# A convolution's skips folded into a table of taps, and GpSimd's work in another order

## The diff under test

The 16 rows of taps are loaded as a table, VectorE adds the skip to each row's tap zero, and the table is stored to DRAM; the Toeplitz matrices of heads 4 to 15 are then read from it as overlapping rows of 256 elements, each partition one element further on. Heads 0 to 3 come from the input as before, with the skip added by GpSimd. For this the context's rows are laid in reverse order on the host, and the diagonal is turned. GpSimd makes the first chunk's products too, makes all of the first half's products before its first sum, and takes other pairs to sum (8 instead of 7). The low parts go by chunks of 128 columns: two chunks before the last two sums, four after them. TensorE first runs 40 transposes that nothing reads. Gains are made behind the loop, and row stores are issued ahead of weight loads.

```diff
-        on_pool = (2, 4, 6, 8, 10, 12, 14)
+        on_pool = (1, 5, 7, 8, 9, 10, 13, 15)
...
+            sp.dma_start(taps_sb, taps).then_inc(in_taps, 16)
+            sp.dma_start(taps_skip, skip[0:1].rearrange("o h -> h o")).then_inc(in_taps, 16)
             sp.dma_start(toep[:, 0:2], ker[:, 0:2]).then_inc(in_toep[0], 16)
             sp.dma_start(toep[:, 2:QH], ker[:, 2:QH]).then_inc(in_toep[1], 16)
             sp.dma_start(ctxT[:, 0, 1:], ctx[0, :, 1:]).then_inc(in_ctx[1], 16)
+            sp.dma_start(x_sb[:, QB:B], x[:, QB:B]).then_inc(in_x[2], 16)
+            sp.wait_ge(taps_ready, 1)
+            sp.dma_start(t_dram, taps_sb).then_inc(taps_stored, 16)
+            sp.wait_ge(taps_stored, 16)
             for n in range(1, HC):
-                sp.dma_start(toep[:, n * QH:(n + 1) * QH], ker[:, n * QH:(n + 1) * QH]).then_inc(in_toep[n + 1], 16)
-            sp.dma_start(x_sb[:, QB:B], x[:, QB:B]).then_inc(in_x[2], 16)
+                sp.dma_start(toep[:, n * QH:(n + 1) * QH], bass.AP(
+                    tensor=t_dram.tensor, offset=t_dram.offset + n * QH * (P + L) + 1,
+                    ap=[[1, P], [P + L, QH], [1, L]])).then_inc(in_toep[n + 1], 16)
             sp.dma_start(ctxT[:, 1], ctx[1]).then_inc(in_ctx[2], 16)
...
-            sp.wait_ge(split_lo, 4)
-            w_load(sp, 0)
-            w_load(sp, 1)
...
             z_store(0)
+            sp.wait_ge(split_lo, 2 * CH - 1)
+            w_load(sp, 0)
+            w_load(sp, 1)
+            z_store(1)
             sp.wait_ge(unit_done, LAST)
             w_load(sp, 6)
-            z_store(1)
...
-            def low_part(i):
+            def low_part(v):
                 pool.wait_ge(split_hi, 1)
-                c, n = divmod(i, 2)
-                f = slice(n * FS, (n + 1) * FS)
-                nc.gpsimd.tensor_tensor(sgu[1][:, c, f], sgu_raw[:, c, f], sgu[0][:, c, f].bitcast(F32),
-                                        ALU.subtract).then_inc(split_lo, 1)
+                m = rows_of(v)
+                starts = (v * P, FS + FS % P + v * P) if m == P else (v * P,)
+                for f0 in starts:
+                    f = slice(f0, f0 + (P if m == P else 2 * m))
+                    nc.gpsimd.tensor_tensor(sgu[1][:, :, f], sgu_raw[:, :, f], sgu[0][:, :, f].bitcast(F32),
+                                            ALU.subtract).then_inc(split_lo, 1)
...
+            pairs(0, 0, (0, 1, 2))
             add_skip(0)
+            pairs(0, 1, (0,))
             add_skip(1)
-            pool.wait_ge(kv0_ready, 3)
-            for hc in range(1, HC):
-                pairs(0, hc, (0, 1, 2))
-                add_skip(hc + 1)
-            pool.wait_ge(skip_added, HC + 1)
-            sum_units(2)
-            sum_units(4)
+            pairs(0, 1, (1, 2))
+            pairs(0, 2, (0, 1, 2))
+            pairs(0, 3, (0, 1, 2))
+            sum_units(1)
+            pool.wait_ge(skip_added, 2)
             pairs(1, 0, (0, 1, 2))
-            sum_units(6)
             pairs(1, 1, (0, 1, 2))
+            sum_units(5)
+            sum_units(7)
+            pairs(1, 2, (0, 1, 2))
             sum_units(8)
-            pairs(1, 2, (0, 1, 2))
+            sum_units(9)
+            pairs(1, 3, (0, 1, 2))
             sum_units(10)
-            pairs(1, 3, (0, 1, 2))
             low_part(0)
             low_part(1)
-            sum_units(12)
-            low_part(2)
-            low_part(3)
-            sum_units(14)
+            sum_units(13)
+            sum_units(15)
             count_choices(0)
+            for v in range(2, CH):
+                low_part(v)
...
+            dve.wait_ge(in_taps, 32)
+            V.tensor_tensor(taps_sb[:, P:P + 1], taps_sb[:, P:P + 1], taps_skip, ALU.add).then_inc(taps_ready, 1)
             q_scales(0)
             normalise()
-            dve.wait_ge(in_ctx[0], 16)
-            product(V, 0, 0, 0, kv0_ready)
-            product(V, 0, 0, 1, kv0_ready)
-            product(V, 0, 0, 2, kv0_ready)
             transposed_out()
...
-                    if k == 3:
-                        gains(0)
...
             units_sum(PAIRS - 1)
 
+            gains(0)
             sh_mul(0)
...
             pe.wait_ge(consts, 6)
+            for n in range(WARM):
+                T.transpose(PREP[3][:, 0:P], ident[:], ident[:])
...
+                if v < CH:
+                    pe.wait_ge(split_lo, min(2 * v + 2, 2 * CH - 1))
                 if v == 0:
                     pe.wait_ge(t_out, 1 + NB)
-                    pe.wait_ge(split_lo, 4)
```

More of the change, by code:

```diff
@@ L7, with build @@
 ALU, ACT, AX = mybir.AluOpType, mybir.ActivationFunctionType, mybir.AxisListType
-def build(nc, x, ctx, g_xattn, g_ffn, ker, skip, w_norm, w_router, w_gu, w_down, sw_gu,
-          sw_down, w_sgate, w_norm_row, out, z_dram, y_dram):
+def build(nc, x, ctx, g_xattn, g_ffn, ker, taps, skip, w_norm, w_router, w_gu, w_down, sw_gu,
+          sw_down, w_sgate, w_norm_row, out, z_dram, y_dram, t_dram):
     P, B, L = x.shape
-    NHEAD = ker.shape[1]
+    NHEAD = taps.shape[0]
     HD = P // NHEAD
@@ L37, in build @@
     RX, RY = 8, 4
+    WARM = 40
+    OWN_Q = 3
     CH = -(-FS // P)
@@ L55, in build @@
         tanh_g = sb("tanh_g", [P, 2])
-        skip_sb = sb("skip_sb", [P, NHEAD])
+        skip_sb = sb("skip_sb", [P, QH])
         primed = sb("primed", [P, 2])
@@ L72, in build @@
         rv = sb("rv", [P, 2, QB])
-        z_bias, b_scale, b_bias, b_gain = (sb(n, [P, QB]) for n in ("z_bias", "b_scale", "b_bias", "b_gain"))
+        z_bias = sb("z_bias", [P, QB])
+        b_scale, b_bias, b_gain = (sb(n, [P, 2, QB]) for n in ("b_scale", "b_bias", "b_gain"))
         z = sb("z", [P, B, D])
@@ L114, in build @@
         sgu_raw = wgu[:].rearrange("p r n c f -> p (r n c f)")[:, 0:4 * FS].rearrange("p (c f) -> p c f", c=2)
+        taps_home = slot_hot[:].rearrange("p b k s -> p (b k s)").bitcast(F32)[0:NHEAD]
+        taps_sb = taps_home[:, 0:P + L]
+        taps_skip = taps_home[:, P + L:P + L + 1]
         toep_flat = toep[:].rearrange("p h l -> p (h l)")
@@ L120, in build @@
         CHUNK = NE * QH * NC
-        diag = kv_flat[:, 4 * CHUNK:4 * CHUNK + NHEAD * P].rearrange("p (h t) -> p h t", h=NHEAD)
+        diag = kv_flat[:, 4 * CHUNK:4 * CHUNK + QH * P].rearrange("p (h t) -> p h t", h=QH)
+        turned = kv_flat[:, 4 * CHUNK + QH * P:4 * CHUNK + (QH + 1) * P]
         back = kv_flat[:, 0:B * TOPK * D].rearrange("p (t k d) -> p t k d", t=B, k=TOPK)
@@ L143, in build @@
             "in_skip in_gates in_small in_shared in_sdn in_norm z_stored y_zeroed out_done")
+        in_taps, taps_ready, taps_stored, turned_ready = sems("in_taps taps_ready taps_stored turned_ready")
         in_ctx = [sem(f"in_ctx{i}") for i in range(3)]
@@ L155, in build @@
             "dve_step mv_ready sd_ready rq_ready q_ready q_ready_dve t_in t_out t_out_dve diag_ready skip_added")
-        kv_ready, kv0_ready, unit_done, unit_read, oT_ready, oT_shared, halved, oT_out, x1_ready = sems(
-            "kv_ready kv0_ready unit_done unit_read oT_ready oT_shared halved oT_out x1_ready")
+        kv_ready, unit_done, unit_read, oT_ready, oT_shared, halved, oT_out, x1_ready = sems(
+            "kv_ready unit_done unit_read oT_ready oT_shared halved oT_out x1_ready")
         mv2_ready, rv_got, norm_ready, gain_ready, z_ready, base_ready, xnT_out, xnT_ready, logits_done, arg_ready, ex_ready, half_ready = sems(
@@ L214, in _ @@
             w_load(sp, 3)
-            sp.wait_ge(pool_step, 3)
+            sp.wait_ge(pool_step, 4)
             sp.dma_start(y_dram.rearrange("(p r) d -> p r d", p=P),
                          zeros.unsqueeze(1).broadcast_to((P, TOPK * B, D))).then_inc(y_zeroed, 16)
-            sp.wait_ge(split_lo, 4)
-            w_load(sp, 0)
-            w_load(sp, 1)
             def z_store(g):
@@ L271, in _ @@
             nc.gpsimd.memset(ones[:], 1.0).then_inc(consts, 1)
-            pool.wait_ge(pool_step, 2)
+            nc.gpsimd.memset(turned, 0.0).then_inc(pool_step, 1)
+            pool.wait_ge(pool_step, 3)
+            nc.gpsimd.affine_select(out=turned, in_=turned, compare_op=ALU.not_equal, fill=1.0, base=1 - P,
+                                    pattern=[[1, P]], channel_multiplier=1).then_inc(turned_ready, 1)
             nc.gpsimd.affine_select(out=ident[:], in_=ident[:], compare_op=ALU.not_equal, fill=1.0, base=0,
@@ L286, in add_skip @@
                 pool.wait_ge(in_toep[n], 16)
-                heads = slice(2 * n, 2 * n + 2) if n < 2 else slice(QH * (n - 1), QH * n)
+                heads = slice(2 * n, 2 * n + 2)
                 pool.wait_ge(diag_ready, heads.stop)
@@ L292, in pairs @@
                 for n in parts:
-                    pool.wait_ge(in_ctx[2 if g else 1], 16)
+                    pool.wait_ge(in_ctx[2 if g else min(hc, 1)], 16)
                     if g * HC + hc >= KR:
@@ L397, in _ @@
             act.dma_start(x_sb[:, GB:QB], x[:, GB:QB]).then_inc(in_x[1], 16)
-            act.dma_start(skip_sb[:], skip).then_inc(in_skip, 16)
```

(62 more changed lines are left out.)

## The computation

```python
# cross attention: a long convolution of outer products of the context
kv = einsum('bhil,bhjl->bijhl', k_, v_)              # k = v = ctx, 16 heads of 8
y = irfft(rfft(kv, 2*L) * rfft(ssm_kernel, 2*L))[..., :L]
out = einsum('bijhl,bhil->bjhl', y + kv * D[h], layernorm(x))
x = x + tanh(g_xattn) * out                          # x is 8 x 128 x 256

# feed forward: 32 experts (top 4), and a shared MLP of width 704
xn = rmsnorm(layernorm(x)) * w_norm
sh = silu(xn @ sw_gate) * (xn @ sw_up) @ sw_down
moe = top-4 of 32 experts, weighted, on the rows of xn
x = x + tanh(g_ffn) * (layernorm(x) + moe + sigmoid(xn @ w_shared_gate) * sh)
```

## The kernel as it stood

| | |
|---|---|
| median of 3 runs | 209.8 us (209.48 to 210.03) |
| the profiled execution | 211.59 us, span 209.7 us |
| busy share: TensorE, VectorE, GpSimd, ScalarE | 88%, 56%, 61%, 39% |
| the stretch 38 to 50 us: VectorE, GpSimd busy | 11.86 of 12 us, 11.69 of 12 us |
| the stretch 120 to 190 us: TensorE busy | 68.49 of 70 us |
| DMA share from 13 to 20, 20 to 38 and 38 to 50 us | 1.04, 1.05, 0.15 |
| later units of TensorE start at | 16.86, 17.82, 18.80 us |
| 4 MB of zeros to `y_scratch` | issued at 17.9 us, landed 24.4 us later |

### Its profile

The page is one execution under the profiler, slowest core; times in us unless marked ns, Lnnn a source line. Parts: engine busy times, 40 slices in busy tenths (PEclk is TensorE's granted clock), DMA queues, the critical chain, the costliest instruction groups (busy, mean ns, idle before and its releaser), DMA issues.

```text
span 209.7 us, 2939 instructions
## 1 busy us (share of the span) xinstructions
PE 183.9 (88%) x888; PEld 141.2 (67%) x888; DVE 117.0 (56%) x298; ACT 81.4 (39%) x193; POOL 127.1 (61%) x140
## 2 busy tenths in 40 slices
PE   0289589978959999989999999999999998999990
PEld 0257366645747897866777677776777775888870
DVE  0828988999993959445242222232233223138895
ACT  2560466008535576113454344343344442811110
POOL 3389969999998071077777777777777434300000
PEclk9999999999978999999999999999999999999997
DMA  5899999500039976023489999989833111199702
GB/s 134 311 404 381 289 357 384 203 2 2 0 128 303 312 271 226 0 63 109 108 263 301 316 293 313 314 283 316 287 113 109 65 48 64 50 320 348 232 0 100
DMA packets 21262, 42.58 MB, mean 203 GB/s; under 512 B 3078, under 2 KB 14283, under 8 KB 21248
## 3 DMA queue, kind: packets, MB, share of 16 engines
q1 hardware_dynamic: 17600, 34.05, 48.9%
q0 software_dynamic: 3072, 8.08, 12.4%
q10 hardware_dynamic: 576, 0.27, 0.6%
HBM read 32.22 MB, written 10.49 MB: 204 GB/s over the span
## 4 chain that ended last, share of the span: by engine, by line
PE 58%; POOL 15%; DVE 13%; DMA 9%; issue 3%; ACT 1%; DVEq 0%; POOLq 0%; ACTq 0%
PE banks L1089 14%; PE banks L1010 13%; PE banks L1110 11%; PE banks L1023 8%; DMA y_scratch<-toep,row_to 7%; POOL kv L262 6%; POOL sgu_lo L302 4%; POOL prod L310 3%; PE banks L1077 3%; PE banks L924 3%; DVE x_sb L873 3%; PE banks L1101 3%; DMA x_sb<-in_x 2%; POOL prod L312 1%; DVE kv L262 1%
## 5 line engine op out<-in xcount | busy, mean ns | idle before, releaser
L351 POOL DMA_INDIRECT y_scratch<-toep,row_to x32 | 33.4, 1044 | 17.2 <-ACT toep L499 11.4
L346 POOL DMA_INDIRECT toep<-z_scratch,row_of x32 | 31.4, 982 | 17.1 <-DVE row_of L715 7.6
L775 DVE TENSOR_TENSOR act_u<-act_g,banks 128x176 f32<-128x176 f32 x32 | 10.8, 338 | 41.8 <-ACT act_g L493 41.8
L924 PE MATMUL banks<-kv,toep 128*128 128x384 f32 x64 | 28.5, 529 | 5.3 <-DVE prod L621 3.5
L1089 PE MATMUL banks<-wgu,xeT 128*128 128x352 f32 x80 | 27.0, 460 | 0.0
L1023 PE MATMUL banks<-sdn,sa 128*128 128x256 f32 (+1 forms) x96 | 23.0, 382 | 0.7 <-DVE sa L760 0.7
L499 ACT ACTIVATE toep<-banks 128x256 f32<-128x256 f32 x32 | 12.3, 384 | 27.0 <-PE banks L1110 14.4
L1110 PE MATMUL banks<-wdn,toep 88*128 88x256 f32 x80 | 21.0, 384 | 1.8 <-DVE toep L781 1.0
L262 POOL TENSOR_TENSOR kv<-ctxT 128x512 f32<-128x512 f32 x21 | 21.3, 1041 | 0.6 <-DVE kv L262 0.6
L781 DVE COPY toep<-banks 88x256 f32<-88x256 f32 x32 | 13.5, 421 | 14.2 <-PE banks L1101 14.2
L1023 PEld LDWEIGHTS banks<-sdn,sa 128*128 128x128 f32 (+1 forms) x96 | 17.8, 189 | 4.1 <-DVE sa L760 1.2
(11 more groups left out here) (130 smaller groups left out, 331.7 us busy)
## 6 DMA issues: line engine op xcount, KB each, us to landing
wgu<-in_w_gate_up SPq DMA_DIRECT2D x10, 704.0 KB
kv<-in_w_gate_up SPq DMA_DIRECT2D x6, 704.0 KB
y_scratch<-xnT SPq DMA_DIRECT2D x1, 4096.0 KB, 24.4
kv<-y_scratch SPq DMA_DIRECT2D x8, 512.0 KB, 7.3
wdn<-in_L_ffn_w_down SPq DMA_DIRECT2D x10, 352.0 KB
kv<-in_L_ffn_w_down SPq DMA_DIRECT2D x6, 352.0 KB
toep<-in_L_xattn_ssm_kernel SPq DMA_DIRECT2D x3, 512.0 KB, 8.4
wgu<-in_sw_gate_up SPq DMA_DIRECT2D x2, 704.0 KB, 9.7
```

The costliest lines, as they stand in the source:

```text
L346: nc.gpsimd.indirect_dma_start(xe[:, e % RX], None, z_dram, bass.IndirectOffsetOnAxis(ap=row_of[:, e:e + 1], axis=0)).then_inc(in_xe[e % R ...
L351: nc.gpsimd.indirect_dma_start(y_dram, bass.IndirectOffsetOnAxis(ap=row_to[:, e:e + 1], axis=0), ye[:, e % RY], None, bounds_check=TOPK * ...
L775: V.tensor_tensor(act_u[:, e % 2], act_g[:, e % 2], bank[e % 2][:, F:2 * F], ALU.mult).then_inc(a_ready, 1)
L924: T.matmul(o, toep[:, h, 0:P], pairs, start=True, stop=False)
```

## Expected

GpSimd and VectorE together bound the kernel until the first shared matmul, with TensorE nearly full behind it; both sides gave about 7.5 us, a little was taken off for the table's round trip: 203.2 us, range 199.5 to 207.0.

## On the chip

The kernel now needs 2.9% less time.

The changed kernel takes 203.28 us (median of 10 runs, 202.81 to 205.04) against 209.8 us before; the ratio is 0.971 with a 95% interval of 0.9672 to 0.9747. The profiled execution took 203.5 us, its span is 201.7 us. Some executions of a kernel run a per cent or more longer than its others, at a lower clock, and are left out of the ratios; the profiled execution of before (211.59 us, 1.8 us above the median) was one of them, so the spans differ by 8.0 us where the medians differ by 6.5.

What follows compares the result with a forecast made beforehand.

Steps and rivals of the forecast that it cites:

- an earlier first shared matmul would move the end by about as much: Behind the shared MLP's first matmul TensorE is nearly full, so starting it earlier moves the end by about as much.
- GpSimd's side would be ready near 52: Ahead of the first shared matmul: 5.6 us less GpSimd work and 2 us from starting earlier, ready near 52.
- The terms: GpSimd ahead of that matmul: loses skip adds 3.8 and low parts about 4.8, gains products 3.0; earlier start worth 2 us.
- the last piece: GpSimd's row from 55.56 to 59.85 before the change, taken as the final low-part piece the first shared matmul waits for.
- warmed transposes and earlier products would start VectorE 3.2 us sooner: At the first units, where VectorE idles 3.76 us: warming and earlier products start it about 3.2 us sooner.
- VectorE is a bound of its own: VectorE must come forward too: gain instructions (2.1 us) behind the units, a reduction (1.2) to GpSimd; 6.5 us in all.
- the zeros land later through the table's round trip: Zeros that must leave the transposed activations' tile land some microseconds after 42.3, their reader comes forward to about 45.
- its two sides' 7.5: GpSimd and VectorE, ahead of the first shared matmul, both ready near 52; each gives about 7.5 us.
- the two sides: GpSimd's and VectorE's work ahead of the first shared matmul, summed separately, each ready near 52.

## Afterwards

### Why the prediction was right

The main cause: in the profiled executions the first matmul of the shared MLP starts 8.0 us earlier (52.04 instead of 60.00 us), because the chain of GpSimd and VectorE ahead of it is shorter, and from it to the end both kernels take 149.7 us. Forecast were 203.2 us, measured 203.28.

Undoing parts of the change says what counts. Without the warming transposes the kernel took 205.7 us, and that matmul started at 54.98; with the skips of heads 4 to 15 added by GpSimd again, 205.6 us; with both undone, 206.2 us, and it started at 54.67. With all of GpSimd's low-part pieces put ahead of its last two sums the kernel took 208.0 us, though the matmul still started at 52.25: the loss stood behind it, a hole of 4.2 us on TensorE until those sums were done and a lower clock after it. With all three undone it took 212.3 us and the matmul started at 55.48, still 4.5 us earlier than before. What carries these 4.5 us no run took apart; the wait for one chunk's low parts instead of all of them is an estimated 3.3 us of it, as with all three undone the low parts ended at 58.81.

- That an earlier first shared matmul would move the end by about as much: right in the sum, though two amounts cancelled in it. From that matmul to the first expert matmul it took 35.5 us before (60.00 to 95.51) and 35.7 us after (52.04 to 87.69). Before, 1.5 us of this were lost to the clock; after, TensorE idled 2.4 us in it instead of 1.1.
- That GpSimd's side would be ready near 52: in its mechanism right, in size too careful. The four pieces left ahead of the last two sums ended at 49.6, 10.2 us before the low parts had ended (59.85), not 7.6. The terms held (low parts 4.8, three skip adds 3.8, products of the first chunk 3.0 the other way, a start at 5.9 instead of 8.2); what the sum had no term for is that GpSimd idled 2.7 us on the way there before (0.53, 0.63 and 1.56) and 1.0 after, and that its first two skip adds took 0.5 us less. VectorE, not GpSimd, then released the matmul. (The row from 55.56 to 59.85, which the forecast calls the last piece, holds two pieces.)
- That warmed transposes and earlier products would start VectorE 3.2 us sooner: it was 2.5 (15.66 to 13.13). The warming itself ran until 10.27 and so held back the query transposes, which began at 10.11; without it they began at 9.95 but took 1.94 us instead of 1.04, and the first two units about 1.9 us each instead of 0.97.
- That VectorE is a bound of its own and gains 2.1 us by the three gain instructions moved out of the loop: this step was wrong. With them put back into the loop the kernel took 203.5 us, 0.2 more and within the spread; VectorE waited 2.87 us for GpSimd's sum of pair 10 in that stretch and they fitted in. The sum came out (VectorE's low half of the activations ended at 51.98 instead of 58.3) because GpSimd's chain, on which VectorE waits there, moved by as much, and because that instruction itself took 1.21 us instead of 2.19.
- That the zeros land later through the table's round trip: they landed at 44.7 instead of 42.3 (issued at 20.8, 23.9 us on the way), and ScalarE waited 1.25 us for them. VectorE reached the low half only at 50.77, ScalarE had the high half at 47.5, so it cost nothing at the end, and the 0.9 us by which the forecast stayed below its two sides' 7.5 were not owed to it. With the straight loads and GpSimd's adds back the kernel was slower, not faster.
- That the two sides could be judged apart: half right. Skips and warming are worth 2.3 and 2.4 us each when undone alone, but 2.9 together (206.2 us), not 4.7 (their sum): they lie on two chains, GpSimd's own work and VectorE's units, that meet at GpSimd's sums of pairs 5 and 7.

One part of the gain was not in the forecast, and it makes the close hit partly luck. Before, TensorE idled 2.6 us ahead of the shared MLP; its first three matmuls still went at full pace, and then the granted clock fell to 0.50, the lower level of 1.2 GHz, from about 60.7 to 64.1 us. Eight matmuls started 3.38 us apart in all (60.80 to 64.18) instead of 1.84 at 0.23 each, so 1.5 us were lost. After, the hole is 1.3 us and the clock stays at 1.00, 2.4 GHz.

The mean granted clock of whole runs shows the same in the times. Of the 16 runs of before that the experiments are compared with, six with 0.993 or more took 207.55 to 208.64 us, one with 0.992 took 209.37, and nine with 0.985 to 0.987 took 209.26 to 210.43. Of the 12 runs of the changed kernel, five with 0.993 or more took 203.02 to 203.50 us, five with 0.989 to 0.992 took 202.81 to 203.66, and two with 0.987 and 0.982 took 204.58 and 205.04. At a like clock the change is thus worth about 5 us, between the medians of the upper groups (208.2 and 203.2) as between those of the lower (209.9, and 204.8 of two runs), though these runs were not all made side by side. The rest of the 6.5 us, about 1.5, is that the kernel before ran in the lower group more often than not and the changed one seldom. The forecast had 6.6 us for the shorter chain alone. That the shorter hole is what keeps the clock up fits the traces but is not shown by itself, as no run changed the hole and nothing else.

The Trainium skill ("TensorE: Matmul & The Clock Gate", section "HAM oscillation — how this bites in real kernels") says that waits between bursts of matmuls put the clock gate back to its lower level, so that the next burst starts slow. The traces agree that 0.50 comes with the longer holes: in the run with the low parts put ahead the clock fell within the hole of 4.2 us and the next burst started slow; behind the hole of 2.6 us before, three matmuls went at full pace first.

The span of the profiled executions fell by 8.0 us and the medians by 6.5, since the profiled execution of before was itself 1.8 us above its median; what made it longer is not shown. The row stores' new place did not matter by the trace: the gathers wait for VectorE's row numbers in both kernels (7.62 and 7.61 us). The first chunk's products on GpSimd alone were not tried.

### What to carry to other kernels

Where a helper engine's results release a main engine that is full from there on, order the helper's work by what is needed first: pieces of a chunk's size behind the sums that others wait for were worth 4.7 us here at the same amount of work, some 1.9 of it by the clock. Price an instruction moved off an engine only after looking what ended that engine's next wait: 2.1 us of VectorE's busy time were worth 0.2 us at most, as it then waited for GpSimd longer. Before crediting a forecast that hits, compare runs of a like clock: of 6.5 us here about 5 were the change's shorter chain. Two savings on chains that meet are worth the smaller shift, not their sum (2.3 and 2.4 us alone, 2.9 together), and a shorter hole ahead of a dense stretch of matmuls may also keep the clock up, though no run showed that alone.

### What the runs showed of the hardware

- Small VectorE instructions stretch while GpSimd adds or multiplies two tensors: the gain instruction on 128x4 elements took 1.08 us at 41.65 (gains within the loop) and 0.22 us at 56.35 in the changed kernel, where GpSimd idled until 56.50. It goes the other way too: the add of 128x256 on GpSimd that began at 50.93, beside VectorE's low half, took 1.53 us instead of 0.61. The Trainium skill ("GPSIMD Engine Reference", section "8. Key points") says that GpSimd shares its SBUF interfaces with VectorE and that they contend when a VectorE instruction has two SBUF inputs or a mode with two ports; the second pair of rows agrees, as VectorE's low half reads two tensors in SBUF, and in which mode the gain instruction ran no row shows.
- The first units after an idle start ran at half the speed (transposes 1.94 us for eight instead of 1.04, units 1.9 us instead of 0.97) though the granted clock in the records reads 1.00 for that stretch, from 9 to 15 us; behind the 40 warming transposes they ran at full pace. What slowed them no row shows. A clock of 1.00 there does not vouch for full pace; the durations tell.
- Loads of skewed, overlapping rows of 1 KB from a 24 KB table in DRAM were no slower than straight ones from the input: 512 KB landed in a median of 5.6 us against 8.4 us before, though fewer other loads stood ahead of them.
